# Two-layer attention kernel: the last query projection and extra products between the first score tiles, key groups loaded one at a time, a query part moved from ScalarE to GpSimd

## The edit

The last projection is cut into four pieces of two products, one behind each of the first four row tiles. Behind tiles 4 to 15 stand two products each, behind tiles 16 to 20 one each, which write a free bank that nothing reads. The sum over the output weights' magnitudes is cut into four column blocks behind tiles 16 to 19, and the first unit's first column scores move ahead of tile 21, from ahead of tile 23. Keys of groups 2 and 3 are loaded ahead of group 1's copy; `keys` loads one group a call, and groups 7, 0 and 1 are loaded in units 1, 2 and 3, behind `collect`, where the kernel before loaded 6 and 7 ahead of unit 1 and both 0 and 1 in unit 1. The high part of later queries is rounded by GpSimd as soon as VectorE is done with them. The load of the channel scales (CS) moves from unit 4 to unit 6, and one GpSimd pair of units moves out of its loop.

```diff
@@ -369,9 +369,8 @@
 
             def keys(g):
 
-                sp.wait_ge(sem("ks_loaded"), (g or KVH) * KS_SEM - 2 * KS_SEM)
-                for g in (g, g + 1):
-                    load_group(KS[:, g], g, "ks_loaded")
+                sp.wait_ge(sem("ks_loaded"), (g + (KVH if g < 2 else 0)) * KS_SEM - 2 * KS_SEM)
+                load_group(KS[:, g], g, "ks_loaded")
 
             def load_tail(dst, src, wide=False):
                 src = A[src]
@@ -450,31 +449,32 @@
             load_qs(1, 1)
             sp.wait_ge(sem("split_done"), len(EARLY))
             sp.dma_start(RAWF[:], A["wf"]).then_inc(sem("wf_loaded"), 16)
+            for g in (2, 3):
+                load_group(KS[:, g], g, "ks_loaded")
             sp.wait_ge(sem("proj_done"), len(PROJ))
             load_group(KN, 1, "kn_loaded")
             load_ones(KN)
-            for g in (2, 3):
-                load_group(KS[:, g], g, "ks_loaded")
             sp.wait_ge(sem("qp_done"), 2)
             load_qs(2, 0)
             sp.wait_ge(sem("mt_done"), 1)
             load_maxima(0, 0)
             keys(4)
+            keys(5)
             ahead(0, 0)
             queries(0, 1, 0)
             keys(6)
 
             for U in range(1, UNITS - 3):
                 collect(U - 1, (U - 1) % 2, (U - 1) // 2, ((U - 1) // 2 + 1) % 2)
+                if U < 4:
+                    keys((U + 6) % KVH)
                 if U % 2 == 0:
                     publish(U // 2 - 1, U // 2 % 2)
                 ahead(U, U % RING)
                 if U % 2 == 0:
                     fetch(U // 2 - 1, U // 2 % 2)
                 queries(U, (U + 1) // 2 + 1, U % RING)
-                if U == 1:
-                    keys(0)
-                if U == 4:
+                if U == 6:
                     sp.wait_ge(sem("cs_zero"), 1)
                     for e in range(NTERM):
                         sp.dma_start(CS[RGAP * e:RGAP * e + EXP], A["cs"]).then_inc(sem("cs_loaded"), 16)
@@ -604,6 +604,10 @@
                 pool.tensor_scalar(FIN[:], YC[:], 0.0, 0.0, ALU.mult, ALU.add).then_inc(sem("guard_step"), 1)
                 pool.wait_ge(sem("guard_step"), i * 3)
                 pool.tensor_tensor(YP[:, 0], YP[:, 0], YN[:], ALU.add).then_inc(sem("guarded"), 1)
+                pool.wait_ge(sem("qs_loaded"), i * (2 * QS_SEM))
+                pool.wait_ge(sem("finite_done"), i * 2 + len(EARLY))
+                pool.sem_inc(sem("qp_free"), 1)
+                pool.tensor_copy(QP[:, 0], YC[:]).then_inc(sem("part_hi"), 1)
                 rest(i + (len(EARLY) - 1), YC[:], [QP[:, e] for e in range(2)])
                 pool.wait_ge(sem("split_done"), i + len(EARLY))
                 pool.sem_inc(sem("qp_done"), 1)
@@ -626,11 +630,12 @@
                 halves_pair(i - 1, i & 1)
 
             two_units(1)
+            two_units(2)
             pool.wait_ge(sem("kf_loaded"), KS_SEM)
             pool.wait_ge(sem("kn_loaded"), KS_SEM)
             pool.wait_ge(sem("ks_loaded"), KVH * KS_SEM)
             pool.memset(CS[:], 0.0).then_inc(sem("cs_zero"), 1)
-            with pool.Fori(2, PAIRS - 1) as i:
+            with pool.Fori(3, PAIRS - 1) as i:
                 two_units(i)
             pool.wait_ge(sem("css_high"), 1)
             pool.tensor_tensor(CSS[RGAP * 2:], CS[RGAP * 2:], f32(CSS[RGAP * 2:]), ALU.subtract).then_inc(sem("css_done"), 1)
@@ -846,9 +851,6 @@
                 act.activation(MT[:, par], PS[0:2 * MAXT, key_bank(max_turn(U)), 0:P], ACT.Copy).then_inc(
                     sem("mt_done"), 1)
 
-            act.wait_ge(sem("qs_loaded"), 2 * QS_SEM)
-            act.wait_ge(sem("finite_done"), len(EARLY) + 2)
-            high_part(YC[:], QP[:, 0])
             maxima(0, 0)
             act.wait_ge(sem("abso_sums"), 1)
             act.activation(SOB[:], PS[:, 6], ACT.Copy, scale=1.0 / DIM).then_inc(sem("sob_means"), 1)
@@ -897,7 +899,7 @@
                     act.activation(dst[:, C], src[:, C], ACT.Identity, bias=NMR[:, t:t + 1],
                                    scale=RSTD[:, t:t + 1]).then_inc(sem(parted("xe", t)) if C else sem("xe_half"), 1)
 
-            def attend(U, par, first, last, q):
+            def attend(U, par, first, last):
 
                 for s in range(TT):
                     S = U * TT + s
@@ -928,11 +930,6 @@
                     if last and s == 7:
                         columns_x(2)
                         exps(1)
-                    if s == 6 and q is not None:
-
-                        act.wait_ge(sem("qs_loaded"), q * (2 * QS_SEM))
-                        act.wait_ge(sem("finite_done"), q * 2 + len(EARLY))
-                        high_part(YC[:], QP[:, 0])
 
             def take_num():
                 act.wait_ge(sem("num_chosen"), 1)
@@ -943,11 +940,10 @@
                 act.wait_ge(sem("last_normal"), 1)
                 act.activation(EHO[P // 2:, PAIRS - 1], ONF[P // 2:], ACT.Copy).then_inc(sem("last_high"), 1)
 
-            attend(0, 0, True, False, None)
-            for U in range(1, UNITS - 2):
-                attend(U, U % 2, False, False, U // 2 + 2 if U % 2 and U < UNITS - 3 else None)
-            attend(UNITS - 2, 0, False, False, None)
-            attend(UNITS - 1, 1, False, True, None)
+            attend(0, 0, True, False)
+            for U in range(1, UNITS - 1):
+                attend(U, U % 2, False, False)
+            attend(UNITS - 1, 1, False, True)
             act.wait_ge(sem("pv_done"), UNITS * TT)
             act.wait_ge(sem("on_loaded1"), (PAIRS - 1) * ON_SEM)
             act.activation(OT[:, 1], PS[:, 6], ACT.Copy).then_inc(sem("ot_done"), 1)
@@ -1534,11 +1530,11 @@
                     if half and t >= 1:
                         transpose3(pe, t - 1)
                 if half:
-                    def project(u):
+                    def project(u, ks=range(KT)):
 
                         kind, c, T = PROJ[u]
                         bank = PBANK[u % 4]
-                        if u >= 4:
+                        if u >= 4 and 0 in ks:
                             pe.wait_ge(sem("ys_done"), u - 3)
                         cs = slice(DIM * c, DIM * c + DIM)
                         if kind == "v":
@@ -1550,12 +1546,13 @@
                                                         SGKV[:, k, P:2 * P], start=(k == 0 and x is XNH),
                                                         stop=(k == KT - 1 and x is XNL))
                         else:
-                            for k in range(KT):
+                            for k in ks:
                                 w = SGKV[:, k, 0:P] if kind == "k" else SGQ[:, k, P * T:P * T + P]
                                 for x in (XNH, XNL):
                                     ins = pe.matmul(PS[:, bank], w, x[:, k, cs], start=(k == 0 and x is XNH),
                                                     stop=(k == KT - 1 and x is XNL))
-                        ins.then_inc(sem("proj_done"), 1)
+                        if KT - 1 in ks:
+                            ins.then_inc(sem("proj_done"), 1)
 
                     pe.wait_ge(sem("xnl3_done"), 4)
                     for u in range(2):
@@ -1563,9 +1560,14 @@
                     transpose3(pe, TT - 1)
                     project(2)
                     pe.wait_ge(sem("xnl3_done"), TT)
-                    for u in range(3, len(PROJ)):
+                    for u in range(3, len(PROJ) - 1):
                         project(u)
 
+
+            def busy(count):
+
+                for _ in range(count):
+                    pe.matmul(PS[:, 7], SGKV[:, 0, 0:P], SGQ[:, 0], start=True, stop=True)
 
             def keys(U, g):
                 return (KF, KN)[U] if isinstance(U, int) and U < 2 else KS[:, g]
@@ -1789,7 +1791,7 @@
             pe.wait_ge(sem("qs_loaded"), QS_SEM)
             pe.wait_ge(sem("kf_loaded"), KS_SEM)
             for n in range(MAXT + AHEAD):
-                if n == MAXT + AHEAD - 1:
+                if n == MAXT + AHEAD - 3:
                     pe.wait_ge(sem("mt_done"), 1)
                     pe.wait_ge(sem("ks_ones"), 16 * LANES * 3)
                     for j in range(REP):
@@ -1799,12 +1801,21 @@
                     pe.wait_ge(sem("kn_loaded"), KS_SEM)
                 for c in range(CH):
                     score_rows(n, n // MAXT, n // MAXT, n % MAXT, c, n < 2)
+                if n == 0:
+                    pe.wait_ge(sem("ys_done"), len(PROJ) - 2)
+                if n < KT:
+                    project(len(PROJ) - 1, (n,))
+                elif n < MAXT + AHEAD - 3:
+                    busy(2 if n < MAXT else 1)
                 if n == MAXT + 1:
                     pe.wait_ge(sem("ys_done"), len(PROJ))
                     maxima(0, 0)
-                if n == MAXT + 4:
+                if MAXT <= n < MAXT + KT:
+                    k = n - MAXT
                     pe.wait_ge(sem("abso_done"), 4)
-                    pe.matmul(PS[:, 6], ONES[:], RAWO[:, 0], start=True, stop=True).then_inc(sem("abso_sums"), 1)
```

(3 more changed lines are left out.)

## The computation

```python
x = x + block_masked_linear(layernorm(x))        # 1024 tokens x 512
x = x + ffn_q40(layernorm(x))                    # hidden 1376, 4-bit weights
# attention: 32 query heads, 8 key heads, head dimension 16
s = jnp.maximum(jnp.mean(jnp.abs(weight), axis=1), 1e-08)
y = jnp.einsum('bsi,oi->bso', layernorm(x), jnp.sign(weight / s[:, None])) * (s * scale_param)
q, k, v = jnp.nan_to_num(y, nan=0.0, posinf=1e6, neginf=-1e6)  # each, cut into heads
attn = softmax(einsum('bhqd,bhkd->bhqk', q, k) / 4.0)
x = x + bitnet_linear(einsum('bhqk,bhkd->bhqd', attn, v), o_weight, o_scale)
x = x + routed_sign_linear(layernorm(x))         # 8 experts' channel scales
```

## Baseline

| what | value |
|---|---|
| median of 3 runs | 712.49 us (710.89 to 714.29) |
| the profiled execution: time, span | 716.15 us, 714.4 us |
| busy TensorE, VectorE, ScalarE, GpSimd | 94%, 81%, 55%, 29% |
| first product of the prologue | 275.44 us |
| first weighing, in step 1 of unit 0 | 309.67 us |
| granted TensorE clock, 268 to 286 us | 0.86 |
| granted TensorE clock, 286 to 322 us | 0.50 |
| granted TensorE clock, 322 to 328 us | 0.73 |
| granted TensorE clock, 328 to 364 us | 1.00 |
| granted TensorE clock, 370 to 380 us | 0.50 |

### Its profile

How to read it: one execution, slowest core, us unless ns; L and a number is a source line. 1 busy time by engine, 2 the same in 40 slices (tenths; PEclk the granted TensorE clock), 3 DMA queues, 4 the chain that set the end, 5 groups by cost and what they waited for, 6 DMA issues and landing times.

```text
span 714.4 us, 12023 instructions
## 1 busy us (share of the span) xinstructions
PE 671.4 (94%) x4406; PEld 388.5 (54%) x4406; DVE 575.2 (81%) x775; ACT 396.0 (55%) x736; POOL 206.4 (29%) x205
## 2 busy tenths in 40 slices
PE   2896999999999998999989999999999999997996
PEld 1685888787888885343333333333333333343774
DVE  6899787517776887968977999999999999682784
ACT  2341333202331135057967889898888988766352
POOL 2534232102320124212105023050403212063496
PEclk9999999999999998558987999999999999999989
DMA  8712533202200045202121121101211110000011
GB/s 295 176 30 69 154 118 104 73 1 77 71 1 0 1 119 145 69 26 56 44 76 26 33 53 24 41 17 32 48 32 47 31 42 10 10 25 9 1 45 75
DMA packets 24367, 41.14 MB, mean 58 GB/s; under 512 B 8160, under 2 KB 9504, under 8 KB 23800
## 3 DMA queue, kind: packets, MB, share of 16 engines
q1 hardware_dynamic: 24312, 40.40, 21.0%
HBM read 25.42 MB, written 2.22 MB: 39 GB/s over the span
## 4 chain that ended last, share of the span: by engine, by line
PE 67%; DVE 16%; issue 6%; ACT 4%; POOL 3%; SPq 2%; DMA 1%; POOLq 0%; DVEq 0%; ACTq 0%
PE PS L1599 21%; PE PS L1614 19%; PE PS L1449 5%; PE PS L1451 5%; PE PS L1450 5%; PE PS L1580 4%; PE PS L1556 3%; DVE sb_MX L1213 2%; DVE sb_XN L1035 2%; ACT sb_PR L908 2%; PE PS L1627 2%; DVE sb_N L1080 1%; SPq L368 1%; DVE sb_HF L1133 1%; DVE sb_UU L1127 1%
## 5 line engine op out<-in xcount | busy, mean ns | idle before, releaser
L1213 DVE TENSOR_REDUCE sb_MX<-PS 128x1 f32<-128x1024 f32 x256 | 304.8, 1219 | 28.0 <-PE PS L1580 25.8
L908 ACT ACTIVATE sb_PR<-PS 128x512 f32<-128x512 f32 x512 | 274.9, 599 | 61.8 <-PE PS L1599 43.8
L1580 PE MATMUL PS<-sb_KS,sb_QS 48*128 48x512 f32 x448 | 170.5, 456 | 2.2 <-DVE sb_MX L1213 2.2
L1614 PE MATMUL PS<-sb_PR,sb_VS 128*32 128x256 f32 (+1 forms) x1856 | 165.4, 429 | 0.1
L1599 PE MATMUL PS<-sb_QS,sb_KS 50*128 50x512 f32 x448 | 160.0, 451 | 1.1 <-ACT sb_PR L908 0.7
L1599 PEld LDWEIGHTS PS<-sb_QS,sb_KS 50*128 50x128 f32 x448 | 67.0, 187 | 91.2 <-ACT sb_PR L908 67.6
L1614 PEld LDWEIGHTS PS<-sb_PR,sb_VS 128*32 128x32 f32 x1856 | 37.0, 109 | 80.8 <-issue 54.4
L1580 PEld LDWEIGHTS PS<-sb_KS,sb_QS 48*128 48x128 f32 x448 | 69.1, 188 | 5.5 <-DVE sb_MX L1213 5.3
L1449 PE MATMUL PS<-sb_XNH,sb_WH 128*128 128x512 f32 x176 | 69.5, 395 | 2.6 <-DVE sb_XNL L1045 1.8
L1450 PE MATMUL PS<-sb_XNL,sb_WH 128*128 128x512 f32 x176 | 69.0, 392 | 0.0
L1451 PE MATMUL PS<-sb_XNH,sb_WL 128*128 128x512 f32 x176 | 68.8, 391 | 0.0
(11 more groups left out here) (197 smaller groups left out, 1000.9 us busy)
## 6 DMA issues: line engine op xcount, KB each, us to landing
sb_QS<-sb_QP SPq DMA_DIRECT2D x96, 64.0 KB, 2.2
sb_P<-in_p SPq DMA_DIRECT2D x22, 256.0 KB, 2.8
sb_S<-in_s SPq DMA_DIRECT2D x22, 256.0 KB, 4.2
sb_KS<-sb_KP SPq DMA_DIRECT2D x48, 64.0 KB, 2.5
sb_S<-in_s SPq DMA_DIRECT2D x44, 64.0 KB, 2.4
sb_X<-in_x SPq DMA_DIRECT2D x4, 512.0 KB, 8.8
out<-sb_ZO SPq DMA_DIRECT2D x8, 256.0 KB, 2.0
sb_NUM<-sb_OT SPq DMA_DIRECT2D x60, 32.0 KB
```

What stands on the lines that cost most here:

```text
L908: act.activation(PR[:, s % 2, j], PS[:, key_bank(key_turn(U, s, j))], ACT.Exp, scale=float(HD) ** -0.5).then_inc(sem("exp_done"), 1)
L1213: dve.tensor_reduce(MX[:, par, i % LANES, i // LANES:i // LANES + 1], PS[:, b:b + 2], mybir.AxisListType.XY, ALU.max).then_inc(sem("max_do ...
L1580: ins = pe.matmul(PS[:, b + c], QS[at:at + SROWS, slot, j, P * qt:P * qt + P], keys(n // MAXT if isinstance(n, int) else None, g)[at:at + ...
L1614: ins = pe.matmul(PS[at:at + 32, 6, qs], VS[:, par, s], PR[:, s % 2, j, qs], start=(s == 0 and b == 0), stop=(s == TT - 1 and b == blocks ...
```

## Expected

TensorE was taken to bound the kernel from the prologue on, except VectorE's maxima in 24 row tiles. Gains of 1.8, 4.3, 5.8 and 8.1 us sum to 20.0 us, less about half for new waits: 693 us, between 689 and 702.

## Timing with the edit

New time over old: 0.9926, so faster.

The changed kernel takes 705.48 us (median of 14 runs, 702.78 to 707.78), where the kernel before took 712.37 us in runs beside it (14 runs, 704.15 to 719.26). The ratio is 0.9926, with a 95% interval of 0.990 to 0.9952: 0.74% faster, some 5 us, where 20 were forecast and the range ended at 702 us. Medians are of all runs; ratios leave disturbed runs out. The profiled execution took 703.36 us, its span is 701.6 us.

A forecast was written before the change was run, and what follows sets the result against it.

The forecast's parts named there:

- the last projection: In the prologue: 8 of 25 products, 1.8 us, go into slack behind VectorE.
- the row tiles: In the prologue: 26 tiles at 1.15 us, some 30 us, replace 34.2 us, a gain of 4.3 us.
- unit 0's steps at full clock: In unit 0: four steps take 2.61 us in place of 4.07 us, gaining 1.46 us each, 5.8 us.
- a stop in unit 2: In unit 2: with the denominators ahead of the keys, TensorE's standstill and clock fall go, gaining 8.1 us.
- the extra products still fit under 1.15 us: In the row tiles: extra products roughly double TensorE's work, yet a tile stays within VectorE's 1.15 us.
- the clock holds: From the prologue into unit 0: with the extra products TensorE's clock was expected to hold; 5.8 us in unit 0.
- the rounding moved from ScalarE to GpSimd: ScalarE work moved to GpSimd: it was not limiting and counts for nothing.

## Looking back

### Why the prediction was wrong in its size

**The main cause of the measured outcome is the order of the transfers on SyncE's queue.** With that order alone the old kernel went to 0.9885 of its time (0.9847 to 0.9923), about 8 us; the whole change went to 0.9926 (0.990 to 0.9952), and in a second comparison to 0.989 (0.9852 to 0.9928). With the old order put back into the changed kernel it was at 0.996 (0.9919 to 1.0002), 710.43 us beside the changed kernel's 703.85 us on the same chip. The work around the prologue, for which 11.9 of the 20 us were forecast, brought little that the times can show.

The forecast of 20.0 us was 1.8 us for the last projection, 4.3 us for the row tiles, 5.8 us for unit 0's steps at full clock and 8.1 us for a stop in unit 2. The two profiled executions lie 12.8 us apart: 4.2 us up to unit 0's output, 8.1 us in unit 2, some 0.5 us behind it. The medians lie only 6.9 us apart. The gains were read in an execution of 716.15 us, 3.8 us over the old kernel's later median, and were subtracted from a median.

**Right: the stop in unit 2, forecast at 8.1 us.** The old kernel issued twelve key transfers, 8.51 us of queue, ahead of the denominators that VectorE waits for. VectorE waited 2.70 us for them, TensorE stood still for 2.23 us, its clock fell, and unit 2 took 28.4 us. With the denominators ahead of the keys it takes 20.3 us in every trace; with the old order put back into the changed kernel it took 28.3 us. Both traces of the old order come from executions 3.8 and 4.5 us over their medians, so how often the stop comes at its full price is not shown.

**Wrong: "the extra products still fit under 1.15 us" a tile.** This is the step that failed first. At full clock a tile of the old kernel took 1.13 us, and TensorE idled 0.40 us of it (timeline of TensorE, before):

```profile
278.62 0.73 PE L1580 MATMUL PS<-sb_KF,sb_QS 48*128 48x512 f32 x2 [0.40 <-DVE sb_MX L1213]
279.75 0.73 PE L1580 MATMUL PS<-sb_KF,sb_QS 48*128 48x512 f32 x2 [0.40 <-DVE sb_MX L1213]
```

Two products at 0.226 us, as in a row, would about fill that gap. Between the tile's own products, which use 48 rows of the array where the extra ones use 128, the extra ones take 0.33 us, and so do the tile's own: a tile takes 1.32 us, and TensorE sets the prologue's pace, not VectorE. From the first tile to the first weighing the forecast was some 30 us in place of 34.2; it took 35.0 us (273.41 to 308.41). The 21 tiles up to 301.01 us took 27.6 us, 3.5 us more than at 1.15 us each, and the rest of the excess lies behind them. The first weighing came 1.3 us earlier, all of it from a prologue that starts 2.0 us earlier without the last projection ahead of it, where 1.8 + 4.3 = 6.1 us were forecast for projection and tiles.

With extra products of 48 rows, in the half of the array that the tile leaves free, both pairs started together (282.18 us both), and the pace was 1.13 us again. That run takes away two things at once, the switch between the two kinds and the running one after the other, so which of them costs is left open. The Trainium skill says in "TensorEngine Tiling (Array Packing)", section Key Properties, that a change of tiling mode drains TensorE while different tiles of one mode can work in parallel. The traces agree with the second by that common start; the first no run here shows by itself, only that two products of 128 rows between tiles take 0.2 us more than in a row (0.66 against 0.45 us).

Without any extra product, at half clock, tiles came every 1.27 us (2.35 us of VectorE for two and 0.18 us of waiting), more than the 1.13 us at full clock in the old kernel but less than 1.32: up to tile 15 the full clock with its extra products gained nothing. It paid where the pieces of the sum over magnitudes stand: tiles 17 to 19 took 1.30 to 1.43 us, against 1.87 to 1.90 us at half clock.

**Wrong: "the clock holds", so four steps of unit 0 gain 5.8 us.** It held through 28 us of the prologue and fell at 302 us, as soon as the extra products ended and TensorE waited for ScalarE and VectorE (0.15 us busy in the 0.60 us up to 302.2 us). It was back just before 316 us, so the first two steps still took 4.07 and 3.77 us (weighings at 308.41, 312.48 and 316.25 us), and up to unit 0's output 2.9 us were gained in place of 5.8. With extra products carried on through these waits the clock did not fall and the first four steps took 2.6 us each, yet the ratio was 0.9895 (0.985 to 0.994): the stretch to the first weighing was 1.4 us longer, which gave back half of what the clock brought, and the other 1.2 us are less than the ratio can show.

**Wrong: what the half clock cost was read from one execution.** The profiled old kernel had its clock back near 325 us, four slow steps into unit 0. With the same prologue and only the key order changed it was back near 313 us, after one, and unit 0's output was taken 55.3 us after the first tile, not 59.4; the kernel whose clock never fell needed 56.0. So what stood to be gained was less than the 5.8 us forecast for the steps in some executions. The Trainium skill says in "TensorE: Matmul & The Clock Gate", section What's actually happening, that the chip's watch over TensorE runs freely and doesn't start anew with a kernel, so that the point of the change varies, by 0.5 us either way. These two traces agree that it varies, but they lie 12 us apart, and no run here shows what sets the place.

Without any extra product the clock was down for 37 us and the kernel still went to 0.9872 (0.9829 to 0.9916). Its trace needed 59.6 us from the first tile to unit 0's output, the changed kernel's 57.2 us, and the times do not show that difference. Whether the prologue's part is worth up to 0.8% or nothing is left open: its interval holds both. Open too is whether the changed kernel is faster than the key order alone; the two ran on different chips and their intervals overlap. Their traces differ most where none of these edits stands: from unit 13's output to the end of the span took 110.0 us with the key order alone and 105.7 us in the changed kernel (596.32 to 706.4 us, 595.90 to 701.6 us), with the clock falling four times there in place of two and a last fall at the very end in both.

**Right as far as shown: the rounding moved from ScalarE to GpSimd counts for nothing.** Units 3 to 12 took 204.0 us before (383.52 to 587.55) and 204.3 us after (371.32 to 575.61). In the prologue of the kernel without extra products TensorE waited 0.31 us for GpSimd; whether the moved work is behind that was not tested.

### What to carry to other kernels

Before paying for a clock, ask who sets the pace at the low one: where it is mostly another engine, there is little to win, and filler can cost more than it brings; price it by its place, among products of another shape. Where one engine issues all transfers, put the small one that is waited for ahead of the large ones with time to spare. And a stage whose length hangs on when the clock returns is to be read from several traces, or the price of one execution is forecast as a gain.

### What the runs showed of the hardware

- Pairs of products of 128 rows alternating with pairs of 48 rows take 0.33 us a product at full clock, where products of 128 rows in a row take 0.226; products of 48 rows in the two halves of the array start together (282.18 us both).
- The clock fell without a long stop: before it, in the kernel with extra products of 48 rows, TensorE had idled 0.40 to 0.59 us a tile (1.00 up to 285 us, 0.50 from 286 us). With the same count of products at 1.32 us a tile and no such gaps it stayed at 1.00.
- Around the prologue the clock came back 14 to 44 us after it fell (302 to 316 us in the changed kernel, 281 to 325 us in the old one), with TensorE busy for 5.0 to 6.0 us of each 6 us all that time.
